# An attention and gate kernel: three of the last pair's four turned contexts move behind those of diagonal block 3

### What does this kernel compute?

```python
x_norm = (x - mu) * rsqrt(var + EPS)              # over 256 channels, x is (4, 256, 64, 64)
x_flat = x_norm.reshape(B, C, H * W)              # C = 256, H * W = 4096 tokens
correlation = einsum('bcn,bcm->bnm', x_flat, x_flat)
attn = softmax(correlation, axis=-1)
context = einsum('bcm,bnm->bcn', x_flat, attn)
s = mean(context + x, axis=(2, 3))
h = relu(s @ w1.T + b1)
cw = sigmoid(h @ w2.T + b2)
out = x + gamma * (context * cw[:, :, None, None])
```

### Which lines change?

The four turned contexts of the pair (2, 3) used to run before the four contexts of the diagonal of block 3. Now the first of them runs ahead of the diagonal's contexts and the other three run behind them, as the last matmuls before the gate. Their accumulators swap banks and turns (`turn_of`). The final block, whose last sum is added outside the loop by `last_context`, is block 2 (`FINAL`) and no longer block 3. The steps at which the sums of blocks 1, 2 and 3 are gathered, made, spread and used move later. The broadcast of the final block's reciprocal sums is copied to SBUF (`z_wide`) for `last_context` alone; `normalise_context` now reads all of them from PSUM.

```diff
@@ tile_order
+        final = p == len(pairs) - 1
         for u in range(TPB):
-            add("flip", j * TPB + u, i, u, True, u == 0, u == TPB - 1, pair=p)
+            if final and u == 1:
+                for t in range(TPB):
+                    add("direct", LAST * TPB + t, LAST, t, True, t == 0, t == TPB - 1)
+            add("flip", j * TPB + u, i, u, True, u == 0, u == TPB - 1, pair=p, acc=int(final))
+        if final:
+            accs.append(LAST)
         accs.append(i)
-    for t in range(TPB):
-        add("direct", LAST * TPB + t, LAST, t, True, t == 0, t == TPB - 1)
-    accs.append(LAST)
...
@@ at_step
     for tile in flips:
-        at_step.setdefault(PAIR_AT[tile.pair + 1] + (TPB + tile.t) // 2, []).append(tile)
+        if tile.pair < PAIRS - 1:
+            at_step.setdefault(PAIR_AT[tile.pair + 1] + (TPB + tile.t) // 2, []).append(tile)
+        else:
+            at_step.setdefault(TILES + LAG if tile.t else TILES - 1, []).append(tile)
...
+        FINAL = pairs[-1][0]
+        def turn_of(n):
+            return 2 * len(accs) - 3 - n if n >= len(accs) - 2 else n
         def acc_bank(n):
-            return ACC + CH * (n % 2)
+            return ACC + CH * (turn_of(n) % 2)
...
-        WHOLE = [0, 2, 5, 6]
-        GATHERED = [3, 6, 8]
-        OWNED = [3, 6, 8]
-        SPREAD = [4, 7, 9]
-        NORMALISED = [4, 7, 9]
+        WHOLE = [0, 2, 5, 9]
+        GATHERED = [3, 6, 10]
+        OWNED = [3, 6, 10]
+        SPREAD = [4, 8, 11]
+        NORMALISED = [4, 8, 11]
...
-        z_wide = e_ring[:, by_v[-1].v % E_SLOTS, :]
+        z_wide = store[:, QB * CH, :]
...
@@ ScalarE
-            act.wait_ge(zb_done, QB)
-            act.wait_ge(el_done, by_v[-1].v + 1)
-            nc.scalar.copy(z_wide, ps[:, side_bank(QB - 1), :]).then_inc(zw_done, 1)
+            act.wait_ge(cn_done, CH * (FINAL + 1))
+            nc.scalar.copy(z_wide, ps[:, side_bank(FINAL), :]).then_inc(zw_done, 1)
...
@@ VectorE, normalise_context
-                if i < QB - 1:
-                    dve.wait_ge(zb_done, i + 1)
-                    dve.wait_ge(acc_done, accs_of[i][-1] + 1)
-                    by = ps[:, side_bank(i), :]
-                else:
-                    dve.wait_ge(zw_done, 1)
-                    dve.wait_ge(acc_done, accs_of[i][-2] + 1)
-                    by = z_wide
+                dve.wait_ge(zb_done, i + 1)
+                dve.wait_ge(acc_done, accs_of[i][-2 if i == FINAL else -1] + 1)
+                by = ps[:, side_bank(i), :]
...
@@ VectorE, last_context
+                dve.wait_ge(zw_done, 1)
                 for k in range(CH):
-                    dve.wait_ge(*((pv_done, by_v[-1].cx + 1) if k else (pv_first, 1)))
+                    dve.wait_ge(*((pv_done, flips[-1].cx + 1) if k else (pv_first, 1)))
...
@@ VectorE, main loop
-                    if done.last and done is not by_v[-1]:
+                    if done.last and done is not flips[-1]:
                         add_context(done)
...
-                if k == TILES + 1:
+                if k == TILES + 2:
                     own_sums(QB - 1)
...
@@ TensorE, main loop
-            for k in range(GROUP, TILES + LAG):
+            for k in range(GROUP, TILES + LAG + 1):
...
-                if k == TILES + 1:
+                if k == TILES + 2:
                     gather_sums(QB - 1)
                     gather_newest()
-                if k == TILES + 2:
+                if k == TILES + 3:
                     spread_sums(QB - 1)
...
+            pe.wait_ge(zw_done, 1)
             pe.wait_ge(pin_done, 1)
```

More of the change, by code:

```diff
@@ L86, in add @@
         if kind == "flip":
-            flips.append(Tile(None, kind, row, blk, t, None, cx, len(accs), first, last, None, (), (), pair, None, None))
+            flips.append(Tile(None, kind, row, blk, t, None, cx, len(accs) + acc, first, last, None, (), (), pair, None, None))
             cx += 1
@@ L1111, in _ @@
             dve.wait_ge(cn_done, (QB + 1) * CH)
-            to = cacc[:, :, cols(QB - 1)]
+            to = cacc[:, :, cols(FINAL)]
             nc.vector.tensor_tensor(to, to, t_ring[:], ALU.add).then_inc(cn_last, 1)
@@ L1124, in _ @@
                 dve.wait_ge(y_ld[j], 16)
-                if j == QB - 1:
+                if j == FINAL:
                     dve.wait_ge(cn_last, 1)
@@ L1204, in context @@
                 if tile.first and tile.acc >= 2:
-                    pe.wait_ge(acc_done, tile.acc - 1)
+                    pe.wait_ge(acc_done, turn_of(tile.acc) - 1)
                 if tile.v == 0:
@@ L1218, in context @@
                                                 stop=(tile.last and c is el_ring))
-                    if tile is by_v[-1] and k == 0:
-                        last.then_inc(pv_first, 1)
                 last.then_inc(pv_done, 1)
@@ L1235, in folded_context @@
                                                 stop=(tile.last and c is low))
+                    if tile is flips[-1] and k == 0:
+                        last.then_inc(pv_first, 1)
                 last.then_inc(pv_done, 1)
```

### What did one profiled run look like?

How to read it: one execution, slowest core, us unless ns; L and a number is a source line. 1 busy time by engine, 2 the same in 40 slices (tenths; PEclk the granted TensorE clock), 3 DMA queues, 4 the chain that set the end, 5 groups by cost and what they waited for, 6 DMA issues and landing times.

```text
span 407.0 us, 6683 instructions; the slowest of 8 cores (403.0 to 407.0 us)
## 1 busy us (share of the span) xinstructions
PE 383.6 (94%) x2096; PEld 188.1 (46%) x2096; DVE 341.0 (84%) x589; ACT 277.9 (68%) x636; POOL 106.9 (26%) x157
## 2 busy tenths in 40 slices
PE   2989989999999999999999999999999999999980
PEld 0125434445445445545455545454444445555650
DVE  2967984878898999899999889999899886657876
ACT  2896687787788696877687767778857785553300
POOL 1675440312222131222223132314322121220000
PEclk9999999999999999999999999999999999999996
DMA  7987991444344444363535464448978979757505
GB/s 212 241 155 72 146 148 13 80 77 70 61 77 80 77 71 85 53 105 52 93 67 100 79 104 79 80 77 147 177 135 115 177 134 120 132 91 124 206 2 206
DMA packets 61573, 43.96 MB, mean 108 GB/s; under 512 B 47009, under 2 KB 47329, under 8 KB 61538
## 3 DMA queue, kind: packets, MB, share of 16 engines
q0 software_dynamic: 13248, 24.12, 35.7%
q1 hardware_dynamic: 48290, 19.41, 24.6%
HBM read 6.43 MB, written 2.10 MB: 21 GB/s over the span
## 4 chain that ended last, share of the span: by engine, by line
PE 72%; DVE 9%; DMA 6%; issue 4%; POOL 4%; ACT 4%; DVEq 0%; ACTq 0%; POOLq 0%; SPq 0%
PE ps L1191 33%; PE ps L1216 26%; PE ps L1233 8%; PE ps L1197 3%; DVE weight L991 2%; DMA xl<-xTl 2%; DMA zsum<-e_ring 2%; DMA store<-xt 2%; DVE cacc L971 1%; POOL xTl L632 1%; DVE store L1130 1%; DVE t_ring L934 1%; POOL xTl L627 1%; ACT e_ring L788 1%; DVE el_ring L942 1%
## 5 line engine op out<-in xcount | busy, mean ns | idle before, releaser
L639 POOL DMA_DIRECT2D zsum<-e_ring x92 | 79.8, 871 | 244.7 <-ACT e_ring L788 229.1
L783 ACT ACTIVATE eh_ring<-t_ring 128x512 f16<-128x512 f32 x104 | 65.5, 630 | 65.8 <-DVE t_ring L934 55.3
L1191 PE MATMUL ps<-xh 128*128 128x512 f16 (+3 forms) x288 | 103.9, 362 | 3.8 <-DMA xl<-xTl 2.9
L934 DVE SCALAR_TENSOR_TENSOR t_ring<-ps,shift 128x512 f32<-128x512 f32 x104 | 71.3, 686 | 40.9 <-PE ps L1191 37.2
L1191 PE MATMUL ps<-xl,xh 128*128 128x512 f16 (+3 forms) x288 | 103.9, 362 | 0.0
L1191 PE MATMUL ps<-xh,xl 128*128 128x512 f16 (+3 forms) x288 | 103.7, 362 | 0.0
L747 ACT ACTIVATE store<-ps,nbias 128x512 f32<-128x512 f32 x128 | 86.8, 680 | 19.9 <-DVE weight L991 19.5
L991 DVE SCALAR_TENSOR_TENSOR weight<-store,rz_row,weight 128x512 f32<-128x512 f32 x120 | 89.4, 745 | 0.8
L1216 PE MATMUL ps<-eh_ring,xTh 128*128 128x512 f16 x208 | 78.8, 379 | 0.1
L1216 PE MATMUL ps<-el_ring,xTh 128*128 128x512 f16 x208 | 78.8, 379 | 0.0
L1216 PE MATMUL ps<-eh_ring,xTl 128*128 128x512 f16 x208 | 78.8, 379 | 0.0
(11 more groups left out here) (126 smaller groups left out, 340.9 us busy)
## 6 DMA issues: line engine op xcount, KB each, us to landing
zsum<-e_ring POOLq DMA_DIRECT2D x92, 256.0 KB, 3.6
store<-xt SPq DMA_DIRECT2D x8, 512.0 KB, 9.8
store<-xq SPq DMA_DIRECT2D x4, 512.0 KB, 6.1
out<-store SPq DMA_DIRECT2D x7, 256.0 KB, 2.6
keep<-keep SPq DMA_TRANSPOSE x24, 3.7
out<-store SPq DMA_DIRECT2D x2, 128.0 KB, 2.3
xh<-xTh SPq DMA_TRANSPOSE x8, 3.7
xl<-xTl SPq DMA_TRANSPOSE x8, 3.8
```

Of the source, the lines that this page charges most:

```text
L639: nc.gpsimd.dma_start(zsum[:, z_copy[v], cols(tile.blk)], e_ring[:, v % E_SLOTS, :], accum_op=ALU.add).then_inc(z_added[v % E_SLOTS], 16)
L783: nc.scalar.activation(eh_ring[:, v % RING, :], t_ring[:, v % EXPONENTS, :], ACT.Exp).then_inc(eh_done, 1)
L934: nc.vector.scalar_tensor_tensor(t_ring[:, tile.v % EXPONENTS, :], ps[:, tile.bank, :], float(2.0 ** (-2 * XS)), shift[:, cols(tile.blk)], ...
L1191: last = nc.tensor.matmul(wide(ps[:, slot, new:]), a[:, tile.row, k, :], channels(c, k, tile.blk * TPB + len(kept), TPB - len(kept)), star ...
```

### How long did it take before?

| | |
|---|---|
| time, median of 3 runs | 408.81 us (407.88 to 409.43) |
| profiled execution: its own time, and the span of its slowest core (core 3) | 409.13 us, 407.0 us |
| spans of the 8 cores | 403.0 to 407.0 us |
| busy: PE, DVE, ACT | 383.6 us (94%), 341.0 us (84%), 277.9 us (68%) |
| chain that ended last, by engine | PE 72%, DVE 9%, DMA 6%, issue 4%, POOL 4%, ACT 4% |
| subtraction of the shift (DVE L934), mean of one | 686 ns |
| exponentials (ACT L783 and L788), mean of one each | 630 ns, 616 ns |
| low part (DVE L942), mean of one | 685 ns |
| context matmul (PE L1216 and L1233), mean of one | 379 ns, overlapping the next |

### Faster or slower?

Slower: a run takes 0.86% more time than it did.

The changed kernel takes 411.85 us (median of 4 runs, 411.60 to 412.22), and the kernel before 408.77 us (median of 4, 407.88 to 409.43): 3.08 us more. The ratio is 1.0086 (95% interval 1.0070 to 1.0102), which is 3.5 us of 408.8, in an interval of 2.9 to 4.2 us that holds the 3.08 us of the medians. The prediction was 409.8 us in a range of 408.3 to 411.2 us. In some executions, whatever the kernel, the cores of one die run at a lower clock over long stretches and take several per cent longer; no such execution is counted here.

The account below looks back on a forecast made before the run. The prediction took TensorE to bound the kernel up to the last contexts. Two new gaps, 1.35 us, less about 0.35 us of removed wait gave 1.0 us more: 409.8 us, range 408.3 to 411.2 us.

Parts of the forecast that it names:

- TensorE bounds the kernel to the last contexts: Whole kernel up to the last contexts: TensorE sets the time; there the chain leaves it.
- at most 0.4 us was to be had behind them: Final product: starts at 394.74 us, by TensorE alone about 394.3, so work behind the sums gains at most 0.4 us.
- the 0.35 us of the sum: Ahead of the final product: the removed wait for copy and normalising of block 3, counted as about 0.35 us saved.
- wait 0.45 us for the broadcast copy of block 1: After the first turned context: TensorE done at about 382.0 us, copy ending at about 382.4, some 0.45 us idle.
- wait 0.9 us for block 1 to be normalised: Ahead of block 2's gathering in the shared bank: TensorE arrives at about 385.5 us, normalising ends at 386.4, 0.9 us idle.
- these gaps, 1.35 us: The two new TensorE waits, for block 1's copy and its normalising: 1.35 us, with the last context ending at about 396.3.
- 1.35 us of gaps less about 0.35 us of the removed wait, 1.0 us more: Whole kernel: the two new TensorE gaps less the removed wait before the final product, 1.0 us more, 409.8 us.

### Why was the prediction right about the waits and wrong about the time?

The main cause of the loss is a fall of TensorE's granted clock from 2.4 to 1.2 GHz on part of the cores, which the new order brought about and the prediction did not have. The change puts the gathering of block 2's sums directly ahead of the gathering of block 3's. These are matmuls of one column each; together they last 2.7 us, and TensorE waits 0.70 us ahead of them. On four of eight cores the clock then fell for more than 3 us, and the stretch from the third diagonal tile to the last final product took 19.5 to 19.7 us instead of 18.0. With the gathering of block 3's sums moved behind one more context and nothing else altered, no core fell and the ratio to the kernel before went from 1.0086 (1.0070 to 1.0102) to 1.0027 (1.0005 to 1.0050): 2.4 us of a loss of 3.5 us by the ratio (3.08 us by the medians). The rest, about 1.1 us, is waits and order. The mean span of all eight cores over all counted runs says the same: 404.65 us before, 407.94 us with the change, and 405.71 us with the gatherings parted (standard errors 0.25 us or less).

Point by point:

- *The prediction said that TensorE bounds the kernel to the last contexts, and that at most 0.4 us was to be had behind them.* Borne out. After, the second final product ends 0.77 us after the last context's matmuls on cores whose clock did not fall, where it was 0.98 before. The wait for the copy and the normalising was removed, and it was worth 0.2 us and not the 0.35 us of the sum.
- *It said that TensorE would wait 0.45 us for the broadcast copy of block 1.* The wait is there, and measures 0.27 or 0.28 us on every core.
- *It said that TensorE would wait 0.9 us for block 1 to be normalised, because blocks 1 and 2 share a bank.* The wait is there, and measures 0.70 us. With a bank of its own for block 2 it was gone, and the stretch went from 17.9 to 17.1 us with the gatherings parted.
- *It said that these gaps, 1.35 us, are all that the contexts' end moves by.* The gaps are 0.98 us, but the end moves by 1.54 us on cores whose clock did not fall. Of the other 0.56 us, about 0.2 is the last diagonal tile's transposes, which wait for ScalarE's copy (0.90 us for the tile's matmuls and transposes in the chain, 0.68 before), and about 0.3 the gatherings (2.72 us after the wait, 2.38 us in two pieces before). These errors partly cancel, and that is luck: the stretch grows by 1.33 us without a fall, where 1.0 was forecast.
- *The step that failed is the sum itself, "1.35 us of gaps less about 0.35 us of the removed wait, 1.0 us more".* It let the gaps be all that the new order costs, and priced all work behind them at 2.4 GHz, as in the rows of the kernel before; that the order could change TensorE's own speed was put at nothing, without a reason. On core 0, which ended last, the context behind the gatherings took 2.29 us instead of 1.32 and the spreadings 1.58 instead of 0.87. That is 1.68 us which no term of the sum had: 1.33 + 1.68 is 3.0 us for this core in this stretch. The kernel's time rose by 3.08 us, but the two are not the same measure: the time is that of the slowest core, and the cores reach the stretch up to 4.4 us apart.

The price of the low clock can be read from the starts of the context matmuls of 512 columns: 388.44, 388.87 and 389.30 us on core 0, 0.43 us apart, and 391.99, 392.20 and 392.42 us later, 0.215 us apart. The Trainium skill, in "TensorE: Matmul & The Clock Gate", section "Wait — 56ns, not 53.3ns?", gives 426.7 ns from start to start at 1.2 GHz and 215.7 ns at 2.4 GHz for that size, and the trace agrees with both.

What the wait does is partly settled. Gatherings on end suffice for a fall: with block 2's sums in a bank of their own, no wait ahead of them, and block 3's partial sums added one step earlier, two of eight cores still fell, and in the kernel before with only the gatherings on end four of eight did. But three wide matmuls of unused work put in the place of the 0.70 us wait brought the ratio from 1.0086 to 1.0045 (1.0028 to 1.0062), with the cores that did not fall unchanged at 18.02 us, so the wait makes the falls costlier. The mean spans bear this out. With the wait in place, putting the gatherings on end costs 2.2 us of mean span (407.94 against 405.71). Without it, it costs 1.1 us with the own bank (405.79 against 404.73) and 0.6 us in the kernel before (405.30 against 404.71); with the wide matmuls in the wait it costs 0.9 us (406.59 against 405.71). Whether the number of falls or their length does it is not settled: 11 of 16 cores fell in two executions of the change and 9 of 24 in the three kernels without the wait, and three of those 11 stayed low for twice as long, and none of the nine; these are few executions. The kernel before with its gatherings on end lost only 0.0006 (0.9988 to 1.0025) in time, though half its cores fell in the profiled execution and took 1.3 to 1.6 us longer each. Its mean span rose by 0.6 us; why still less of that reached the slowest core's time is open.

Without the falls and the 0.70 us wait, no gain or loss of the change is measured: with a bank of its own for block 2's sums and the gatherings parted, its ratio is 0.9999 (0.9986 to 1.0011).

### What carries over to other kernels?

A run of matmuls of one column, here 2.4 to 2.7 us of them, keeps TensorE busy in the profile, and yet its granted clock can fall behind it; so when an order is changed, ask what stands between the pieces of narrow work, and put wide matmuls there. When the spans of the cores split into two groups, compare one stretch with fixed ends on every core: here it told 1.3 us of waits and order on all cores from up to 1.7 us of clock on half of them, which the whole spans hide. When a cost strikes some cores and not others, look at the mean span of all cores beside the time of the slowest. A context kept back to cover a chain at the end is missing where it covered another one before; a bank shared by successive blocks is where that shows.

### What did the hardware show that I had not expected?

- The granted clock fell with TensorE busy all the time: in the kernel before with only its gatherings on end, core 5 has no gap in its rows, and reads 0.58 at 388 to 389 us and 0.50 for the two microseconds after. The Trainium skill, in "TensorE: Matmul & The Clock Gate", section "HAM oscillation — how this bites in real kernels", tells of a clock that falls while TensorE waits for data; here it fell behind narrow matmuls with no wait at all.
- Whether a core falls is not fixed by the program. Eight cores whose rows from the third diagonal tile to the gatherings agree to 0.02 us gave four falls in one execution of the changed kernel and seven in another.
- The low clock lasted a bit over 3 us on most cores that fell and almost 7 us on three, and the cost followed: about 1.6 and 3.1 us.
- TensorE work that nobody uses, 0.65 us in the place of a wait, shortened the changed kernel by 0.0041 of its time, 1.7 us.
